# A graph network on one core: the row copies of the edge features moved into the first edge loop, on SyncE

## The chip, the cores and the metric

One core of a Trainium2 chip. The metric is the device time in microseconds of the whole kernel, the median of several runs; lower is better.

## The reference, cut to what matters

Two message-passing layers over 3125 nodes and 100,000 edges, each followed by a residual and a normalisation over the 160 features of a node. `src` and `dst` name an edge's two nodes, and `dst` is sorted in these inputs.

```
# layer 0
w    = silu(edge_attr_16 @ Wfc1/4) @ Wfc2/8          # 16 columns of each edge
e    = (x @ Wl1)[src]                                # gathered rows
mid  = products of w, e and edge_attr_4
agg  = segment_mean(mid, dst)
x    = layernorm(x + sc(x) + (agg @ Wa) * (agg @ Wl2))
# layer 1
w    = relu(edge_attr_64 @ W_fc1) @ W_fc2            # 64 columns of each edge
xs   = (x @ W_nl)[dst]
tp   = products of w, xs and edge_attr_3
agg  = segment_sum(tp, src) / 32
x    = layernorm(x + gate(agg @ W_out + skip(x)))
```

## The kernel before, in words

**Blocks and steps.** The nodes are cut into 25 blocks of 125. Layer 0 takes the edges in order of `dst`, in pieces of 256 that belong to one block each; two pieces make a step of 512 edges, and 208 steps make the first edge loop (`NSTEP`). Where a piece begins in the list of edges is looked up in a table (`start_i`, helper `piece`, line 397). A turn is eight steps (`UN`), written out one after the other; the helper `turns` (line 342) writes the first turn with fixed numbers and the others as a hardware loop.

**The ordered copies.** The loop does not read the inputs. It reads three tables in DRAM in order of the edges: `ord16` (16 columns), `ordE` (64 columns) and `ordM` (ten columns of numbers about an edge). Because a kernel must also be right for an unsorted `dst`, the tables are filled in two ways: first with the edges as they come, and then, only if the flag `flag_i` says that `dst` is unsorted, GpSimd rewrites all rows in order (lines 540 to 561). With these inputs the flag is 0, so the plain copies are what is used. The plain copies are DRAM to DRAM: `ord16` is one DMA of SyncE (line 450); `ordE` is two DMAs of GpSimd, the first 20,480 rows (line 533) and the rest (line 534). `ordM` is computed on the chip and stored by SyncE with eight DMAs (line 463). SyncE also stores the table of node rows in five DMAs (line 454), as ScalarE evicts them.

**What starts the loop.** SyncE waits for the four filling stores, for `ord16` and `ordM` together (`s_ident`), for the first part of `ordE` and for the tables (lines 467 to 471). DVE waits for `s_ident` as well before it clears the accumulator (lines 1425 to 1427, 1189), combines the counts that ScalarE made (line 942, combined from line 1122) and makes the tables of the second layer; then its edge loop begins. GpSimd waits for the table of node rows. In the loop, ahead of the sixth turn, SyncE waits for the rest of `ordE` (`midway`, line 349, given at line 489).

**A step of the first loop.** SyncE (`load_rows`, line 473) waits until the step seven back has its products (line 477), then for each of the two pieces looks up the start, loads the rows of `ord16` (line 480) and of `ordM` (line 481), and for the first piece copies the 64 columns from `ordE` into `rows1`, where the second layer will gather them (line 401); on every second step it also stores the loaded numbers of an earlier step there (line 405, after a wait, line 487). ScalarE does the second piece's share of these copies on its own queue. GpSimd (`gather_nodes`, line 568) waits for the loaded rows and for the products four steps back and issues four indirect DMAs (line 575), each of which gathers 128 node rows of 640 bytes. TensorE transposes the 16 columns, multiplies them through the two dense layers and scatters the products of the step before with a one-hot matrix; ScalarE evicts, activates and scales the gathered rows (line 912); DVE forms the products (lines 1258 to 1278) and adds the scattered sums to the accumulator (line 1208). When all 208 steps are through, GpSimd goes on with line 582, the finish of layer 0 follows, then a sort, the second edge loop and the finish of layer 1.

Of the kernel before, what the change touches and what calls it, by code (L numbers as in the profile page):

```python
# [5 lines left out]
F32 = mybir.dt.float32  # L6
I32 = mybir.dt.int32
BF16 = mybir.dt.bfloat16
ALU = mybir.AluOpType
# [4 lines left out]
E = 100000  # L14
# [10 lines left out]
STEP = T * TILE  # L25
# [7 lines left out]
UN = 8  # L33
SL = 4
WHOLE = tuple(n // UN for n in NSTEP)
# [29 lines left out]
N_W0, N_W = 14, 17  # L65
WIDE = 112
HALF = 12
FIRST = 5


def gnn_kernel(nc, x, src, dst, edge_attr_16, edge_attr_3, edge_attr_4, edge_attr_64, node_vec1,
               Wfc1, Wfc2, Wsc0, Wsc1, Wl1_0, Wl1_1, Wl2_s, Wl2_v, Wa,
               W_skip0, W_skip1, W_nl0, W_nl1, W_fc1, W_fc2, W_out_s, W_out_v, out):
    with ExitStack() as ctx:
        def sb(name, shape, dt=F32):
            return ctx.enter_context(nc.sbuf_tensor(name, shape, dt))

        def sem(name):
            return ctx.enter_context(nc.semaphore(name))
# [1 line left out]

        table = nc.dram_tensor("table0", (N, F), F32).ap()

        ord16 = nc.dram_tensor("ord16", (E + STEP, 16), F32).ap()
        ordM = nc.dram_tensor("ordM", (E + STEP, META), F32).ap()
        ordE = nc.dram_tensor("ordE", (E + STEP, 64), F32).ap()
        keyD = nc.dram_tensor("keyD", (7 * TILE, TILE), BF16).ap()
        rows1 = nc.dram_tensor("rows1", (NROW + TILE, ROW1), F32).ap()
        perm = nc.dram_tensor("perm", (BASE, 1), I32).ap()
# [48 lines left out]
        start_i = [sb(f"start_i{k}", [1, NPIECE[k]], I32) for k in range(2)]  # L138
        xoff_i = sb("xoff_i", [1, NPIECE[0]], I32)
        accoff_i = [sb(f"accoff_i{k}", [1, NPIECE[k]], I32) for k in range(2)]  # L140
        flag_i = sb("flag_i", [1, 1], I32)
        pow2 = sb("pow2", [128, 8])
        sgn = sb("sgn", [128, 7])

# [94 lines left out]
        banks = pw[:, :, :, :].rearrange("p b (h t) w -> p b h (t w)", h=2)  # L239
# [35 lines left out]
        s_tail = sem("s_tail")  # L275
        s_tailw = sem("s_tailw")
        s_ident = sem("s_ident")
        s_ident64 = [sem("s_ident640"), sem("s_ident641")]
        s_un_in = sem("s_un_in")
        s_un = [sem(f"s_un{n}") for n in range(3)]  # L280
        s_ordered = sem("s_ordered")
# [57 lines left out]
            for a, b in ((0, WIDE), (WIDE, EP)):  # L339
                eng.dma_start(to[a:b], frm[a:b]).then_inc(signal, 16)  # L340

        def turns(eng, k, body, after, midway=None):
            for u in range(UN):
                body(u, u, 0)
            if midway:
                with eng.Fori(1, FIRST) as i:
                    for u in range(UN):
                        body(i * UN + u, u, i)
                midway()
            with eng.Fori(FIRST if midway else 1, WHOLE[k]) as i:  # L350
                for u in range(UN):
                    body(i * UN + u, u, i)
            for s in range(WHOLE[k] * UN, NSTEP[k] + after):
                body(s, s % UN, s // UN)
# [57 lines left out]
        def _(sp):  # L412
# [34 lines left out]

            def same(frm, w):
                return frm.rearrange("(a r) w -> a (r w)", a=16).rearrange("a (b w) -> b a w", w=w)
            sp.dma_start(same(ord16[0:E, :], 1250), same(edge_attr_16, 1250)).then_inc(s_ident, 16)  # L450

            def store_table(g):
                sp.wait_ge(s_ev[0], 3 * GB * (g + 1))
# [12 lines left out]

            sp.wait_ge(s_tailw, 16 * 4)
            sp.wait_ge(s_ident, 16 * 9)
            sp.wait_ge(s_ident64[0], 16)
            sp.wait_ge(s_tabs, 1)  # L470
            sp.wait_ge(s_ordered, 1)

            def load_rows(s, u, turn):
# [11 lines left out]
                if u % 2 == 0 and not before(s, 2):  # L485
                    u2 = (u - 2) % UN
                    sp.wait_ge(rows_in[0][u2], (turn + (1 if u >= 2 else 0)) * 64)
                    put_meta(sp, s - 2, u2)
            turns(sp, 0, load_rows, 0, lambda: sp.wait_ge(s_ident64[1], 16))
            sp.wait_ge(rows_in[0][UN - 2], WHOLE[0] * 64)  # L490
            put_meta(sp, NSTEP[0] - 2, UN - 2)

# [30 lines left out]
        @block.gpsimd  # L523
        def _(pool):
            nc.gpsimd.iota(iota_i, [[1, max(NPIECE)]], base=0, channel_multiplier=0).then_inc(s_iota, 1)
            nc.gpsimd.iota(part_i[:, :], [[1, 1]], base=0, channel_multiplier=1).then_inc(s_iota, 1)

            def same(frm, a, w):
                return frm.rearrange("r w -> (r w)").rearrange("(a b w) -> b a w", a=a, w=w)
            first = FIRST * UN * STEP  # L530
            pool.wait_ge(s_x, 32)
            pool.wait_ge(s_e4, 32)
            pool.dma_start(same(ordE[0:first, :], 16, 1024), same(edge_attr_64[0:first, :], 16, 1024)).then_inc(s_ident64[0], 16)
            pool.dma_start(same(ordE[first:E, :], 70, 1136), same(edge_attr_64[first:E, :], 70, 1136)).then_inc(s_ident64[1], 16)

            pool.wait_ge(s_flag, 1)
            unsorted = pool.value_load(flag_i[0:1, 0:1], min_val=0, max_val=E)
            pool.wait_ge(s_posd, 1)

            with pool.If(unsorted != 0):  # L540
                pool.wait_ge(s_ident, 16 * 9)
                for n in range(2):
                    pool.wait_ge(s_ident64[n], 16)
                d16 = edge_attr_16.rearrange("(p c) f -> p (c f)", p=EP)
                d64 = edge_attr_64.rearrange("(p c) f -> p (c f)", p=EP)
                mm_ = meta.rearrange("p c m -> p (c m)")
                flat_in = "p c w -> p (c w)"
                with pool.Fori(0, EC // UC) as j:
                    pool.dma_start(in16.rearrange(flat_in), d16[:, bass.ds(j * (UC * 16), UC * 16)]).then_inc(s_un_in, 16)
                    pool.dma_start(in64.rearrange(flat_in), d64[:, bass.ds(j * (UC * 64), UC * 64)]).then_inc(s_un_in, 16)  # L550
                    pool.dma_start(inM.rearrange(flat_in), mm_[:, bass.ds(j * (UC * META), UC * META)]).then_inc(s_un_in, 16)
                    pool.dma_start(inat, dst_at[:, bass.ds(j * UC, UC)]).then_inc(s_un_in, 16)
                    pool.wait_ge(s_un_in, j * 64 + 64)
                    pool.sem_inc(passed[1], 1)
                    for c in range(UC):
                        to = bass.IndirectOffsetOnAxis(ap=inat[:, c:c + 1], axis=0)
                        pool.indirect_dma_start(ord16[0:E, :], to, in16[:, c, :], None).then_inc(s_un[0], 16)
                        pool.indirect_dma_start(ordE[0:E, :], to, in64[:, c, :], None).then_inc(s_un[1], 16)
                        pool.indirect_dma_start(ordM[0:E, :], to, inM[:, c, :], None).then_inc(s_un[2], 16)
                    for n in range(3):  # L560
                        pool.wait_ge(s_un[n], j * (16 * UC) + 16 * UC)
            pool.sem_inc(s_ordered, 1)

            pool.wait_ge(s_tabs, 1)
            pool.wait_ge(s_scaled, 2)
            pool.wait_ge(s_table, 16 * NG)

            def gather_nodes(s, u, turn):
                pool.wait_ge(rows_in[0][u], (turn + 1) * 64)
                if not before(s, SL):  # L570
                    pool.wait_ge(products[0], s * OPS[0] - (SL - 1) * OPS[0])
                pool.sem_inc(passed[1], 1)
                for t in range(T):
                    src_t = rowsM[:, u, t * META + 7:t * META + 8].bitcast(I32)
                    pool.indirect_dma_start(gath[:, u % SL, t * F:(t + 1) * F], None, table,  # L575
                                            bass.IndirectOffsetOnAxis(ap=src_t, axis=0)).then_inc(gathered[0][u % SL], 16)
            turns(pool, 0, gather_nodes, 0)


            pool.wait_ge(products[0], NSTEP[0] * OPS[0])  # L580
            pool.sem_inc(passed[1], 1)
            nc.gpsimd.iota(keys[0][:, 0:NSTEP[0] * T].bitcast(I32), [[TILE, NSTEP[0] * T]], base=-FILL,
                           channel_multiplier=1).then_inc(s_ppos, 1)
            pool.wait_ge(s_fin[0], NG * FIN[0])
            nc.gpsimd.memset(acc[:, :], 0.0).then_inc(s_clear, 1)

            pool.wait_ge(s_perm, 1)
            pool.dma_start(perm.rearrange("(p c) o -> p (c o)", p=128), perm_i).then_inc(s_permd, 16)  # L588


            pool.wait_ge(x_got, NSTEP[0])
            for b in range(XR):
                pool.wait_ge(x_put[b], 16 * (NSTEP[0] // XR))
            for h in range(2):
                pool.wait_ge(s_putE[h], 16 * NSTEP[0])
            for u in range(UN):
                pool.wait_ge(s_putM[u], 16 * WHOLE[0])

            def gather_rows(s, u, turn):
                pool.wait_ge(rows_in[1][u], (turn + 1) * 32)  # L600
                if not before(s, UN):
                    pool.wait_ge(products[1], s * OPS[1] - (UN - 1) * OPS[1])
                pool.sem_inc(passed[1], 1)
                for t in range(T):
                    pool.indirect_dma_start(gathered_rows(u)[:, t, :], None, rows1,  # L605
                                            bass.IndirectOffsetOnAxis(ap=idx[:, u, t:t + 1], axis=0)).then_inc(gathered[1][u], 16)
            turns(pool, 1, gather_rows, 0)
# [445 lines left out]
        def _(dve):  # L1053
# [84 lines left out]
            def tables(k):  # L1138
                n = NPIECE[k]
                dve.wait_ge(s_tot, k + 1)  # L1140
                if k == 0:
                    cp(flag_i[0:1, 0:1], banks[0:1, 0, 0, 430:431]).then_inc(s_flag, 1)
                link(cp(tot[:, k:k + 1], banks[0:NB, 0, k, 420:421]))
                link(ts(nst[:, k:k + 1], tot[:, k:k + 1], 1.0 / PIECE[k],
# [370 lines left out]
```

## Time and profile before

| | |
|---|---|
| median of 3 runs | 3137.44 us (3129.27 to 3138.11) |
| the profiled execution | 3134.2 us |
| its span, first to last instruction | 3132.5 us |
| TensorE busy | 2678.8 us, 86% of the span |
| DVE busy | 2602.7 us, 83% |
| GpSimd busy | 1719.8 us, 55% |
| ScalarE busy | 1717.4 us, 55% |
| first edge loop, first gather to last | 171 to 1274 us |

The profile calls the engines PE (TensorE, with PEld for its weight loads), DVE, ACT (ScalarE), POOL (GpSimd) and SP (SyncE); a "q" behind a name (SPq) marks what an engine's sequencer does, such as issuing a DMA. Busy times don't hold the issuing of DMAs by SyncE and ScalarE, nor register work; the issuing of gathers by GpSimd is held. An idle time stands with what ended it; "issue" means that the engine waited for nothing that the profile shows. An arrow reads "to <- from".

### The profile page before, as it was taken

The page shows a single profiled execution, that of the slowest core. Times are in us where ns is not written, and L with a number is a line of the kernel's source. Part 1 is how long each engine was busy: PE and PEld are TensorE (multiplying, and loading weights), DVE is VectorE, ACT ScalarE, POOL GpSimd, SP SyncE. Part 2 cuts the span into 40 slices and gives each one's busy share as a digit, 9 for nine tenths or more (in the row PEclk, how much of TensorE's full clock was granted, in tenths as well). Part 3 has the DMA queues.
Part 4 walks back from the last instruction along what each step waited for, and adds up shares of the span by engine and source line. Part 5 has one row for each costly group of instructions (what it writes and reads, how often), then busy time and mean ns, then how long its engine had stood idle before and what let it go on. Part 6 is the DMA issues. An engine that isn't in the chain of part 4 may idle for free. (4 is left out here: it accounts for less than half of the span.)

```text
span 3132.5 us, 64320 instructions
## 1 busy us (share of the span) xinstructions
PE 2678.8 (86%) x11384; PEld 1581.5 (50%) x11384; DVE 2602.7 (83%) x6057; ACT 1717.4 (55%) x5224; POOL 1719.8 (55%) x1675
## 2 busy tenths in 40 slices
PE   3479899989998988897777876999999999999986
PEld 1235454445545444585566653444444444444446
DVE  6079999999999998626867745999999999999975
ACT  3433333333333333222333335888888888888854
POOL 0067777777777777201000005777777777777730
PEclk9999999999999999856999998999999999999995
DMA  9956666666666666402889994333333333333340
GB/s 243 316 99 100 99 101 96 99 97 97 99 99 97 99 99 94 36 1 62 224 216 222 225 225 113 88 88 88 87 88 88 87 88 88 87 88 88 87 39 26
DMA packets 628729, 349.82 MB, mean 112 GB/s; under 512 B 437796, under 2 KB 567491, under 8 KB 628282
## 3 DMA queue, kind: packets, MB, share of 16 engines
q0 software_dynamic: 85808, 191.51, 28.8%
q1 hardware_dynamic: 320800, 74.69, 14.8%
q10 hardware_dynamic: 222048, 82.76, 10.4%
q8 instruction: 32, 0.52, 0.1%
q14 instruction: 41, 0.33, 0.0%
HBM read 269.80 MB, written 138.18 MB: 130 GB/s over the span
## 5 line engine op out<-in xcount | busy, mean ns | idle before, releaser
L623 PE MATMUL pa<-msg,hot 128*125 128x449 f32 (+1 forms) x3328 | 1432.5, 574 | 159.3 <-DVE msg L1278 103.6
L575 POOL DMA_INDIRECT ring<-table,ring x832 | 849.4, 1021 | 385.4 <-issue 210.2
L623 PEld LDWEIGHTS pa<-msg,hot 128*125 128x125 f32 x3328 | 601.5, 191 | 809.5 <-issue 686.4
L912 ACT ACTIVATE gsh<-ring 128x160 f32<-128x160 f32 x832 | 287.9, 417 | 516.5 <-DMA ring<-table,ring 438.9
L1208 DVE TENSOR_TENSOR acc<-acc,pa 125x449 f32 (+1 forms) x832 | 525.0, 631 | 11.2 <-PE pa L623 10.9
L605 POOL DMA_INDIRECT ring<-rows,idx x416 | 427.1, 1027 | 188.2 <-issue 188.2
L605 POOL DMA_INDIRECT x_all<-rows,idx x416 | 428.1, 1029 | 126.7 <-issue 125.8
L623 PE MATMUL pw<-fc,hT 64*128 64x192 f32 (+1 forms) x3328 | 431.8, 358 | 0.0
L623 PE MATMUL pw<-x_all,hot 125*128 x1664 | 333.1, 331 | 89.9 <-issue 75.9
L922 ACT ACTIVATE gsh<-x_all 128x160 f32<-128x160 f32 x1248 | 408.4, 421 | 0.1
L922 ACT ACTIVATE gsh<-ring 128x160 f32<-128x160 f32 x1248 | 408.4, 420 | 0.0
L623 PEld LDWEIGHTS pw<-x_all,hot 125*128 125x128 f32 x1664 | 247.7, 197 | 173.5 <-issue 172.8
L623 PEld LDWEIGHTS pw<-fc,hT 64*128 64x128 f32 x3328 | 296.8, 188 | 70.7 <-DVE msg L1299 65.2
L1017 ACT COPY msg<-pw 128x640 f32<-128x640 f32 x208 | 144.1, 693 | 272.4 <-PE pw L623 191.9
L623 PE MATMUL pz<-efT,fc 64*128 64x128 f32 (+1 forms) x1248 | 274.9, 328 | 1.4 <-ACT hT L905 1.3
L623 PEld LDWEIGHTS pz<-efT,fc 64*128 64x128 f32 (+1 forms) x1248 | 172.3, 190 | 93.4 <-issue 90.7
L588 POOL DMA_DIRECT2D perm<-gsh x1 | 0.6, 613 | 393.2 <-DVE gsh L1460 393.2
L1469 DVE TENSOR_SCALAR hot<-keyb,part 128x512 f32<-128x512 bf16 x208 | 100.8, 486 | 124.3 <-PE pw L623 72.4
L1275 DVE TENSOR_TENSOR msg<-tq,ring 128x768 f32<-128x768 f32 x208 | 198.0, 952 | 0.0
L1297 DVE TENSOR_TENSOR msg<-gsh,pw 128x768 f32<-128x768 f32 x208 | 195.9, 942 | 0.0
L1267 DVE TENSOR_TENSOR tq<-pw,ring 128x256 f32<-128x256 f32 x208 | 87.6, 421 | 87.3 <-ACT gsh L912 70.4
L895 ACT COPY efT<-pz 64x128 f32<-64x128 f32 x208 | 53.9, 259 | 165.2 <-issue 120.9
(234 smaller groups left out, 3285.7 us busy)
## 6 DMA issues: line engine op xcount, KB each, us to landing
rows<-msg ACTq DMA_DIRECT2D x208, 320.0 KB, 5.4
keyb<-keyD SPq DMA_DIRECT2D x104, 256.0 KB, 4.7
ordE<-in_edge_attr POOLq DMA_DIRECT2D x1, 19880.0 KB, 120.4
rows<-ordE SPq DMA_DIRECT2D x208, 64.0 KB
rows<-ordE ACTq DMA_DIRECT2D x208, 64.0 KB
ring<-table,ring POOLq DMA_INDIRECT x832
ring<-ord SPq DMA_DIRECT2D x416, 16.0 KB
ring<-ordM SPq DMA_DIRECT2D x416, 10.0 KB
```

The source lines that it names most:

```text
L575: pool.indirect_dma_start(gath[:, u % SL, t * F:(t + 1) * F], None, table, bass.IndirectOffsetOnAxis(ap=src_t, axis=0)).then_inc(gathered[ ...
L605: pool.indirect_dma_start(gathered_rows(u)[:, t, :], None, rows1, bass.IndirectOffsetOnAxis(ap=idx[:, u, t:t + 1], axis=0)).then_inc(gathe ...
L623: return nc.tensor.matmul(o, l, r, start=start, stop=stop)
L895: nc.scalar.copy(efT[0:S, b1, 0:128], pz[0:S, 0, 0:128]).then_inc(copied[k], 1)
L912: last = nc.scalar.activation(x_sh0[:, b2, t, :], gath[:, u2 % SL, t * F:(t + 1) * F], ACT.Copy, scale=rowsM[:, u2, t * META:t * META + 1])
L922: last = nc.scalar.activation(gsh[:, b2, t, m * F:(m + 1) * F], G2[:, t, X1:ROW1], ACT.Copy, scale=G2[:, t, SH1 + m:SH1 + m + 1])
L1017: nc.scalar.copy(xbuf[:, b, :, :], pw[:, s % 2, :, 0:F]).then_inc(x_out, 1)
L1208: tt(a, a, pa[0:BN, h if PARTS[k] == 2 else b, 0:mw], ALU.add).then_inc(added[k], 1)
L1267: tt(tq[:, :, :], Wt[:, :, 96:160], Gs, ALU.mult).then_inc(P, 1)
L1275: tt(Mv[:, :, :, 0:S], tqb, shs, ALU.mult).then_inc(P, 1)
L1297: tt(Mv[:, :, :, 0:S], X.rearrange("p t (m f) -> p t m f", m=3)[:, :, :, 0:S], Wt[:, :, S:2 * S].unsqueeze(2).to_broadcast([128, T, 3, S]) ...
L1469: ts(hot_all[:, b, :], keys_s, part[:, 0:1], None, ALU.is_equal).then_inc(hot_made, 1)
```

## The change

Before the loop only the first 5792 rows of `ordE` (GpSimd) and of `ord16` (SyncE) are copied. The other 94,208 rows are copied by SyncE in 23 groups of 4096 rows: one group at the head of each of the first 23 turns. A group is eight DMAs, four of 1024 rows of 64 columns (64 rows of 4 KB) and four of 1024 rows of 16 columns (16 rows of 4 KB). From the second group on, SyncE first waits until the group before has landed. The source address comes from the turn's number; the target address has a second register added, which moves the copies aside, behind the table, when `dst` is unsorted (a second number beside the flag, made by one more DVE operation). The DRAM tables are twice as long for that. The wait ahead of the sixth turn goes.

```diff
-FIRST = 5
+COPIED = 23
+FIRST = E - COPIED * 4096
...
-        ord16 = nc.dram_tensor("ord16", (E + STEP, 16), F32).ap()
+        ord16 = nc.dram_tensor("ord16", (2 * (E + STEP), 16), F32).ap()
...
-        ordE = nc.dram_tensor("ordE", (E + STEP, 64), F32).ap()
+        ordE = nc.dram_tensor("ordE", (2 * (E + STEP), 64), F32).ap()
...
-        def turns(eng, k, body, after, midway=None):
+        def turns(eng, k, body, after, copy=None):
+            if copy:
+                copy(0)
             for u in range(UN):
                 body(u, u, 0)
-            if midway:
-                with eng.Fori(1, FIRST) as i:
+            if copy:
+                with eng.Fori(1, COPIED) as i:
+                    copy(i)
                     for u in range(UN):
                         body(i * UN + u, u, i)
-                midway()
-            with eng.Fori(FIRST if midway else 1, WHOLE[k]) as i:
+                eng.wait_ge(s_more, 16 * 8 * COPIED)
+            with eng.Fori(COPIED if copy else 1, WHOLE[k]) as i:
                 for u in range(UN):
                     body(i * UN + u, u, i)
...
-            sp.dma_start(same(ord16[0:E, :], 1250), same(edge_attr_16, 1250)).then_inc(s_ident, 16)
+            sp.dma_start(same(ord16[0:FIRST, :], 1448), same(edge_attr_16[0:FIRST, :], 1448)).then_inc(s_ident, 16)
...
-            sp.wait_ge(s_ident64[0], 16)
+            sp.wait_ge(s_ident64, 16)
...
-            turns(sp, 0, load_rows, 0, lambda: sp.wait_ge(s_ident64[1], 16))
+            aside = sp.value_load(flag_i[0:1, 1:2], min_val=0, max_val=E + STEP)
+
+            def copy(i):
+                if not isinstance(i, int):
+                    sp.wait_ge(s_more, i * (16 * 8))
+                    sp.sem_inc(passed[0], 1)
+                for c in range(4):
+                    r = i * 4096 + (FIRST + c * 1024)
+                    for to, frm, n in ((ordE, edge_attr_64, 64), (ord16, edge_attr_16, 16)):
+                        sp.dma_start(to[bass.ds(r + aside, 1024), :].rearrange("(a r) w -> a (r w)", a=n),
+                                     frm[bass.ds(r, 1024), :].rearrange("(a r) w -> a (r w)", a=n)).then_inc(s_more, 16)
+            turns(sp, 0, load_rows, 0, copy)
...
-            first = FIRST * UN * STEP
             pool.wait_ge(s_x, 32)
             pool.wait_ge(s_e4, 32)
-            pool.dma_start(same(ordE[0:first, :], 16, 1024), same(edge_attr_64[0:first, :], 16, 1024)).then_inc(s_ident64[0], 16)
-            pool.dma_start(same(ordE[first:E, :], 70, 1136), same(edge_attr_64[first:E, :], 70, 1136)).then_inc(s_ident64[1], 16)
+            pool.dma_start(same(ordE[0:FIRST, :], 16, 1448), same(edge_attr_64[0:FIRST, :], 16, 1448)).then_inc(s_ident64, 16)
...
                 if k == 0:
+                    ts(flag_i[0:1, 1:2], banks[0:1, 0, 0, 430:431], 1.0, float(E + STEP), ALU.min, ALU.mult)
                     cp(flag_i[0:1, 0:1], banks[0:1, 0, 0, 430:431]).then_inc(s_flag, 1)
```

## Rows read from the trace of the kernel before

**Rows 1.** Windows: us and busy of each engine, then PEclk, DMA share, GB/s

```profile
36.00:112.00 76.00, 56.72 (x164) 35.35 (x164) 32.42 (x60) 31.29 (x128) 2.86 (x2) 1.00 1.00 312
...
171.00:1274.00 1103.00, 990.33 (x4322) 546.25 (x4322) 1011.32 (x2264) 416.17 (x1441) 849.40 (x832) 0.98 0.66 98
```

**Rows 2.** Groups by line, GpSimd: busy us, mean ns, idle before by what ended it

```profile
L575 POOL DMA_INDIRECT ring<-table,ring x832 | 849.4, 1021 | 385.4 <-issue 210.2 <-DMA ring<-ordM 132.5 <-DVE msg L1278 41.1
```

**Rows 3.** Timeline, GpSimd in the first loop: start us, us, idle before

```profile
171.39 1.02 POOL L575 DMA_INDIRECT ring<-table,ring  x1 [132.17 <-DMA ring<-ordM]
...
213.47 0.95 POOL L575 DMA_INDIRECT ring<-table,ring  x1 [0.30 <-issue]
...
1294.73 0.82 POOL L582 IOTA gsh<- 128x832 int32 x1 [20.71 <-DVE msg L1278]
```

**Rows 4.** Timeline, SyncE's DMA issues in the first loop

```profile
163.77 1.33 SPq L480 DMA_DIRECT2D ring<-ord  x1
...
169.37 0.35 SPq L480 DMA_DIRECT2D ring<-ord  x1
...
201.39 0.34 SPq L480 DMA_DIRECT2D ring<-ord  x1
...
443.74 0.35 SPq L480 DMA_DIRECT2D ring<-ord  x1
444.29 0.33 SPq L481 DMA_DIRECT2D ring<-ordM  x1
444.92 0.66 SPq L401 DMA_DIRECT2D rows<-ordE  x1
446.46 0.34 SPq L480 DMA_DIRECT2D ring<-ord  x1
...
447.63 0.42 SPq L405 DMA_DIRECT2D rows<-ring  x1
449.08 0.35 SPq L480 DMA_DIRECT2D ring<-ord  x1
...
483.67 0.35 SPq L480 DMA_DIRECT2D ring<-ord  x1
```

**Rows 5.** Waits of SyncE, whole span: us in total, times, longest

```profile
SPq L477 <- DVE msg L1278: 45.2, 71, 2.4
```

**Rows 6.** Timelines of ScalarE and DVE ahead of the first loop

```profile
111.38 0.34 ACT L980 ACTIVATE side<-pa,attr 125x96 f32<-125x96 f32 x1
...
126.40 0.19 ACT L942 ACTIVATION_READ_ACCUMULATOR xn<-hot,half 125x1 f32 x1
...
174.90 0.20 ACT L878 COPY gsh<-ring 128x4 f32<-128x4 f32 x1 [4.28 <-DMA ring<-ordM]
...
159.91 10.06 DVE L1189 MEMSET acc<- 125x12000 f32 x1 [85.46 <-issue]
170.00 0.17 DVE L1122 TENSOR_TENSOR cnt<-signs 125x13 f32<-125x13 f32 x1
```

**Rows 7.** DMA issues: count, KB each, us from issue to landing

```profile
ordE<-in_edge_attr POOLq DMA_DIRECT2D x1, 19880.0 KB, 120.4
...
ord<-in_edge_attr SPq DMA_DIRECT2D x1, 6250.0 KB
```

**Rows 8.** Single lines of SyncE: ns min/median/max of an issue, first and last start

```profile
L481 SPq DMA_DIRECT2D ring<-ordM x416: 332/333/1110, 165.3 to 1246.9; - x139
...
L405 SPq DMA_DIRECT2D rows<-ring x104: 405/420/677, 176.9 to 1247.5; - x104
...
L401 SPq DMA_DIRECT2D rows<-ordE x208: 608/647/1122, 165.8 to 1244.9; - x104
...
L450 SPq DMA_DIRECT2D ord<-in_edge_attr x1: 712/712/712, 36.9 to 36.9; - x1
...
L454 SPq DMA_DIRECT2D table<-xp x5: 290/3872/17938, 70.8 to 157.9; - x5
...
L463 SPq DMA_DIRECT2D ordM<-acc x8: 1400/2450/31282, 88.2 to 134.3; - x8
```

More of the change, by code:

```diff
@@ L140, in gnn_kernel @@
         accoff_i = [sb(f"accoff_i{k}", [1, NPIECE[k]], I32) for k in range(2)]
-        flag_i = sb("flag_i", [1, 1], I32)
+        flag_i = sb("flag_i", [1, 2], I32)
         pow2 = sb("pow2", [128, 8])
@@ L277, in gnn_kernel @@
         s_ident = sem("s_ident")
-        s_ident64 = [sem("s_ident640"), sem("s_ident641")]
+        s_ident64 = sem("s_ident64")
+        s_more = sem("s_more")
         s_un_in = sem("s_un_in")
@@ L541, in _ @@
                 pool.wait_ge(s_ident, 16 * 9)
-                for n in range(2):
-                    pool.wait_ge(s_ident64[n], 16)
+                pool.wait_ge(s_ident64, 16)
                 d16 = edge_attr_16.rearrange("(p c) f -> p (c f)", p=EP)
```

## The prediction

> **What bounds the kernel now.** I read the windows first: from 171 to 1274 us, the first edge loop, GpSimd is busy 849 of 1103 us and DVE 1011 [rows 1]. The busier engine is not the bound. The groups by line show why: the 832 gathers of line 575 take 1021 ns each, with idle time "issue" of 210 us and no wait on DVE longer than that same short gap, apart from 132.5 us before the first gather [rows 2]. So GpSimd issues gathers back to back, from 171.39 to 1274.02: 832 in 1102.6 us, 1.325 us each, 5.30 a step of four, 42.4 a turn of eight steps [rows 3]. DVE waits for that.
>
> SyncE is almost as full. Turns of line 350 begin at 443.74 and 483.67 with no wait between: 39.93 us for eight steps [rows 4]. In the whole loop it waits for products (line 477) only 45.2 us, 71 times [rows 5], over 200 steps. Its room is 42.4 - 39.9 = 2.5 us a turn. It begins the ninth step 12.1 us ahead of GpSimd's gathers of that step (201.39, 213.47) [rows 3, 4]. Rows must be ahead by some 5.5 us: step 1 starts at 169.37 and its last load is seen by ACT at 174.90 [rows 4, 6].
>
> Before the loop, the chain goes through the copies. DMA engines are busy 1.00 of the time from 36 to 112 us [rows 1]; the large feature copy lands 120.4 us after its issue, the 16-column copy is 6250 KB on SyncE's queue, issued at 36.9, ahead of the stores [rows 7, 8]. Behind it the stores of lines 454 and 463 take up to 17.9 and 31.3 us to issue [rows 8], so SyncE starts its loads at 163.77, not at 112. DVE stands 85.46 us before the memset at 159.91; ACT made its last count at 126.59 [rows 6].
>
> **The change, part by part.**
>
> Start. The copies before the loop shrink to 5792 rows of 320 bytes, 1.9 of 32 MB. Those counts end then whatever the copies do, since the engines' own chain sets them; DVE's combining of them, at 170.00 now [rows 6], can follow at 126.6: a gain of 43.4 us at most. DVE's clear of 10.1 us needs the stores of line 463: issued from 88.2 as now, their 3.9 MB need 25 us at 312 GB/s of reading and writing, so the clear is done by 123 and hidden [rows 1, 6, 7, 8]. SyncE is freer too: the last eviction ends at 111.72 [rows 6], a table store costs about 0.3 (its shortest, 290 ns) [rows 8], and register loads about 0.9, as the gap before a step's second half [rows 4]: 113.0.
>
> The removed second copy is one issue fewer on GpSimd, which then waits 132 us anyway [rows 2, 3]: nothing. One more DVE operation, on a single number, lies on the start chain: no more than the 0.17 us of the 125x13 at 170.00 [rows 6], left out. No gather moves.
>
> Copies. Each turn SyncE issues eight more DMAs and one wait. No row shows such a copy in the loop. Nearest is line 401, DRAM to DRAM with an address from a register on both sides: 647 ns, after 0.30 us of register work [rows 4, 8]. The other DRAM to DRAM issue of SyncE, line 450, took 712 ns with fixed addresses, so it isn't the registers that make line 401 longer than the 333 to 420 of lines 480, 481 and 405 [rows 4, 8]. Cheapest bound: line 481's 333 after 0.20, 0.53 each; dearest: its longest, 1110, 1.31 each [rows 4, 8]. An added issue can't give time back, so there is no bound below that. I take line 401, 0.95 each, because both of its ends are DRAM. The wait with its count costs 0.15: the gap before a step's first load is 1.03, before its second half, which has no waits, 0.88 [rows 4]. So X = 8 x 0.95 + 0.15 = 7.7 us a turn, between 4.4 and 10.6. The room is 2.5.
>
> What is queued behind: everything SyncE loads for the next steps, which GpSimd, PE and ACT wait for. The lead of 12.1 - 5.5 = 6.6 us at the ninth step is eaten in the first two turns. The new wait on the copies of the turn before is reached some 40 us after their issue. They need: 2 x 1.31 MB at the 312 GB/s of 36 to 112 us [rows 1] = 8.4 us of all engines, or 25 us at the 0.34 that the loop leaves free. The wait ends at once. DMA engines would be at 0.66 x 42.4/47.6 + 8.4/47.6 = 0.76: not the bound. Rows that land late behind the copies cost SyncE nothing until line 487 waits for them two steps (9.5 us) later; that cover is thin, and the range has it.
>
> Sum. SyncE starts at 113.0 + X (the first copy); eight steps as now, 37.6 (163.77 to 201.39); 22 turns of 39.92 + X; GpSimd starts the 185th step 5.5 later; from there it is the slower one again, 24 steps x 5.30 = 127.2; then 20.7 until DVE's last product, as now (1274.02 to 1294.73) [rows 3, 4]. Together 113.0 + 37.6 + 878.2 + 5.5 + 127.2 + 20.7 + 23X = 1182.2 + 23X, against 1294.7: -112.5 + 23X. X = 7.7 gives +64.6 us. The span of 3132.5 becomes 3197.1 and the profiled execution's 3134.2 becomes 3198.8; the median of the runs is 3.2 us above that execution, a tenth of a per cent. I write 3199. What follows the loop is untouched.
>
> **The rivals.**
>
> SyncE's issues are cheap (faster). The place is the same queue in each turn; the price is X, and it decides at 4.9: below, the kernel gains. At line 481's 0.53, X = 4.4: 11 us less, 3123. Below 3.0 GpSimd stays the bound and the whole start is kept: 3134.2 - 43.4 = 3091. For it: three of SyncE's four kinds of DMA in the loop issue in 333 to 420 ns, and a copy has few, long rows. Against: both DRAM to DRAM rows are over 600. The Trainium skill (DMA: Bandwidth & Descriptors, Issuing engines are not separate DMA queues) says that the sequencer's time to initiate a DMA is usually small relative to the DMA itself; by that rule the copies would move into the loop for nothing and 3091 would stand. The rows disagree: 7.7 us of issue a turn stand against 8.4 us of moving. Chance 0.12; another 0.06 that X lies near 4.9.
>
> Issues stall behind the copies (much slower). Before the loop SyncE's issues took up to 31.3 us with a large copy ahead in its queue [rows 8]. If the loads after each group wait like that for a part of the copies' 8.4 to 25 us, X is 10.6 to 15: at 11, +140, 3275. For it: the loop's DMA engines are 0.66 busy already. Against: 320 rows of 4 KB a turn (four times 64 + 16) are a small queue beside the 1280 pieces of 5000 bytes of line 450. The Trainium skill (Perfetto Trace Analysis, DMA Instruction — HWDGE) counts in an issue's reported time the wait for the descriptor generator, and has the buffer of descriptors fill up; the long rows of lines 454 and 463 agree. Chance 0.12.
>
> The start isn't released: something else than the copies holds the stores, and SyncE starts near 164 as now. Then the loss stands without the gain: 3199 + 43 = 3242. The idle rows before 163.77 name only DMA. Chance 0.03.
>
> **How the numbers follow.** The forecast, SyncE as the new bound with X from 5.9 (line 405's 420 ns and 0.30) to 9.5, has 0.67. Of this kernel a measurement can tell about 0.3%, 9.4 us, from no change: X from 4.5 to 5.3. Faster 0.12, same 0.06, slower 0.67 + 0.12 + 0.03 = 0.82. The range runs from X = 4.4 to X = 10.6: 3134.2 - 11 = 3123 to 3134.2 + 131 = 3265; each side leaves out about 0.09.
>
> **What would show it.** Right: ACT's first load of the loop near 127 instead of 170; rows for eight copies at the head of each SyncE turn at about 0.65 us each, 23 groups; turns of SyncE near 47.6 us; the waits of line 477 almost gone; GpSimd's gathers no longer back to back but waiting for row loads; DMA share near 0.76; DVE's last product near 1359. Wrong: gathers still back to back at 42.4 a turn (the issues were cheap), SyncE turns over 50 us (they stall), or a loop that still starts near 170.

## The result, and the profile after

The changed kernel takes 3197.57 us (median of 4 runs, 3195.82 to 3199.32) against 3135.4 us for the kernel before, measured beside it: a ratio of 1.0201, with an interval of 1.0183 to 1.0219. The profiled execution took 3196.53 us, its span 3194.8.

First the start and the turns, on the timeline of SyncE's DMA issues (start us, length us; a row "x3" joins three issues that follow on each other). Lines have moved: 454, 463, 480, 481, 401, 405 of before are 459, 468, 485, 486, 406, 410; the copies are line 503.

```profile
71.69 10.61 SPq L459 DMA_DIRECT2D table<-xp  x2
82.42 21.60 SPq L468 DMA_DIRECT2D ordM<-acc  x8
104.06 10.81 SPq L459 DMA_DIRECT2D table<-xp  x3
117.01 1.47 SPq L503 DMA_DIRECT2D ordE<-in_edge_attr  x1
...
124.82 0.39 SPq L485 DMA_DIRECT2D ring<-ord  x1
...
159.79 0.61 SPq L503 DMA_DIRECT2D ordE<-in_edge_attr  x1
160.71 0.55 SPq L503 DMA_DIRECT2D ord<-in_edge_attr  x1
...
165.78 0.53 SPq L503 DMA_DIRECT2D ord<-in_edge_attr  x1
167.43 0.35 SPq L485 DMA_DIRECT2D ring<-ord  x1
...
208.12 0.59 SPq L503 DMA_DIRECT2D ordE<-in_edge_attr  x1
...
1157.56 0.35 SPq L485 DMA_DIRECT2D ring<-ord  x1
...
1197.31 0.34 SPq L485 DMA_DIRECT2D ring<-ord  x1
```

SyncE issues its first load at 124.82 instead of 163.77 [rows 4]: 39 us gained. Then each turn opens with eight copies: 7.64 us lie between the first copy (159.79) and the first load (167.43), in which SyncE loads nothing. From 167.43 to 1157.56 there are 21 turns, 47.15 us each, against 39.93 [rows 4]; the turn from 1157.56 to 1197.31, at the end of which no copy stands, takes 39.75. Lines 486 and 406 beside the copies take no longer than they took [rows 8], as the single lines show (ns: shortest, median, longest):

```profile
L503 SPq DMA_DIRECT2D ordE<-in_edge_attr x92: 523/527/1474, 117.0 to 1155.1; - x92
...
L503 SPq DMA_DIRECT2D ord<-in_edge_attr x92: 192/526/554, 118.7 to 1155.9; - x92
...
L486 SPq DMA_DIRECT2D ring<-ordM x416: 332/333/1170, 125.4 to 1316.6; - x139
...
L406 SPq DMA_DIRECT2D rows<-ordE x208: 591/626/665, 126.0 to 1314.6; - x104
...
L459 SPq DMA_DIRECT2D table<-xp x5: 272/2263/4209, 71.7 to 112.6; - x5
```

A copy of 64 columns and one of 16, a quarter of its bytes, both take 0.53 us to issue. GpSimd now follows SyncE: its timeline (start, length, idle before and what ended it) at the heads of two turns, and its end.

```profile
503.79 0.94 POOL L588 DMA_INDIRECT ring<-table,ring  x1 [3.27 <-DMA ring<-ordM]
505.04 0.94 POOL L588 DMA_INDIRECT ring<-table,ring  x1 [0.30 <-issue]
...
551.33 0.94 POOL L588 DMA_INDIRECT ring<-table,ring  x1 [3.57 <-DMA ring<-ordM]
...
1356.16 0.82 POOL L595 IOTA gsh<- 128x832 int32 x1 [21.80 <-DVE msg L1292]
```

In 21 turns its first gather waits for the loaded rows, 1.6 to 4.7 us each time; here 47.54 us lie from one such wait to the next. SyncE's load of that step stands at 498.18: a lead of 5.6 us, where it was 12.1 at the ninth step before [rows 3, 4]. The group by line (busy us, mean ns, idle before by what ended it) sums this up:

```profile
L588 POOL DMA_INDIRECT ring<-table,ring x832 | 855.6, 1028 | 442.0 <-issue 291.6 <-DMA ring<-ordM 81.7 <-DVE msg L1283 22.2
```

A gather takes what it took, but 81.7 us in 44 waits now end with a row load. Of the 132.5 us of before [rows 2], 132.17 were the one wait ahead of the first gather [rows 3], so in the loop this kind of wait is new. (The wait ahead of the first gather, 93.77 us now, stands under "issue" in this row.) SyncE's waits on the products, 45.2 us before [rows 5], are gone from its list of waits. The last idle row puts the loop's end at 1356.16 instead of 1294.73 [rows 3], 61.4 us later, of the 62.3 us between the two spans. The rest is untouched.

The windows (us and busy time of PE, PEld, DVE, ACT and POOL, then granted clock, DMA share, GB/s), beside [rows 1]:

```profile
36.00:112.00 76.00, 56.71 (x164) 35.35 (x164) 33.29 (x61) 29.92 (x124) 0.70 (x1) 1.00 0.43 95
...
171.00:1274.00 1103.00, 949.71 (x3988) 526.03 (x3987) 936.43 (x2088) 381.27 (x1327) 778.23 (x756) 0.92 0.62 114
```

Ahead of the loop the DMA engines are no longer full (0.43). In the loop they move 114 GB/s instead of 98 and are busy for less of the time, 0.62. No engine in the row is fuller than before: the bound is in SyncE's issues, which the row doesn't count.

### The profile page after: what moved, and what is told of

Read it like the earlier page. It is cut to its first block and busy times, and to the rows that moved or that the text cites. A ratio compares the mean times of both kernels' runs of the same rounds, so it can differ in the third digit from the quotient of the medians.

```text
span 3194.8 us, 65117 instructions
## 1 busy us (share of the span) xinstructions
PE 2725.3 (85%) x11384; PEld 1609.8 (50%) x11384; DVE 2605.8 (82%) x6058; ACT 1716.7 (54%) x5224; POOL 1724.3 (54%) x1674
## 5 line engine op out<-in xcount | busy, mean ns | idle before, releaser
L636 PE MATMUL pw<-fc,hT 64*128 64x192 f32 (+1 forms) x3328 | 450.4, 369 | 0.0
L636 PEld LDWEIGHTS pw<-fc,hT 64*128 64x128 f32 x3328 | 310.8, 195 | 71.4 <-DVE msg L1313 64.6
L636 PE MATMUL pz<-efT,fc 64*128 64x128 f32 (+1 forms) x1248 | 283.9, 337 | 2.0 <-ACT hT L918 1.3
L891 ACT COPY gsh<-ring 128x4 f32 (+1 forms) x208 | 40.7, 196 | 415.9 <-DMA ring<-ordM 415.9
L636 PEld LDWEIGHTS pz<-efT,fc 64*128 64x128 f32 (+1 forms) x1248 | 180.9, 199 | 68.6 <-issue 61.9
```

Of the source, the lines that this page charges most:

```text
L636: return nc.tensor.matmul(o, l, r, start=start, stop=stop)
```

## The experiments

The theory: the time on SyncE's queue sets the time, 0.85 us for each copy that stands in it. The main rival: the bytes that now move during the loop, or their contention with the gathers, hold the rows up. A ratio is to the kernel before, on the same chip. "Head" is the time from the first copy of a turn to its first load, "turn" the mean of the 21 turns from the second, "end" where DVE's last product ends, all from the timelines of the one profiled execution; time and ratio are from all runs. The kernel before takes 3135 to 3157 us on the chips used, so kernels are compared by their ratios.

| kernel | head us | turn us | end us | time us | ratio (interval) |
|---|---|---|---|---|---|
| the change | 7.6 | 47.15 | 1356.0 | 3197.57 | 1.0201 (1.0183 to 1.0219) |
| two copies a turn | 2.5 | 42.50 | 1258.1 | 3115.01 | 0.9888 (0.9857 to 0.9920) |
| four copies a turn | 4.3 | 43.52 | 1278.4 | 3130.05 | 0.9934 (0.9911 to 0.9957) |
| extra copies, small | 7.6 | 47.22 | 1409.5 | 3256.51 | 1.0327 (1.0294 to 1.0360) |
| extra copies, full | 7.6 | 47.18 | 1407.3 | 3260.21 | 1.0340 (1.0307 to 1.0373) |
| extra copies, none | - | 41.96 | 1301.4 | 3153.49 | 1.0000 (0.9982 to 1.0017) |
| extra from SBUF | 5.4 | 44.96 | 1358.2 | 3202.70 | 1.0149 (1.0121 to 1.0177) |
| extra at fixed addresses | 6.2 | 45.41 | 1366.5 | 3216.99 | 1.0205 (1.0174 to 1.0236) |
| stores to ScalarE | 7.6 | 44.12 | 1289.9 | 3146.44 | 0.9958 (0.9942 to 0.9973) |
| two copies, stores to ScalarE | 2.5 | 42.30 | 1262.4 | 3109.98 | 0.9859 (0.9841 to 0.9877) |
| copies spread over steps | - | 47.41 | 1366.0 | 3220.66 | 1.0194 (1.0173 to 1.0216) |

**Fewer, larger copies.** The same bytes in two copies of 4096 rows, and in four of 2048.

```diff
-                for c in range(4):
-                    r = i * 4096 + (FIRST + c * 1024)
+                for c in range(1):
+                    r = i * 4096 + (FIRST + c * 4096)
...
-                        sp.dma_start(to[bass.ds(r + aside, 1024), :] ...
+                        sp.dma_start(to[bass.ds(r + aside, 4096), :] ...
```

> Same bytes in the loop, but each group is two DMAs of 4096 rows instead of eight. Theory (the number of issues on SyncE's queue sets the turn): eight issues add 7.3 us to a turn, 0.83 each and some 0.7 for the wait and the turn's head, so two add 2.3 and a SyncE turn takes 42.1 us, under GpSimd's 42.4. GpSimd is the bound again and the earlier start is kept: 3135 - 41 = 3094 (3088 to 3106), gathers back to back. Rival (the copies' bytes in the loop cost the time, by contention or by delaying loads in the queue): the bytes are all there, so 3180 to 3200.

> Each group is four DMAs of 2048 rows. Theory: 4.0 us a turn, SyncE turns of 43.9 us, the bound by little; 3121 (3105 to 3135). Rival (bytes): 3180 to 3200, as with eight.

Both beat the kernel before, by 35 and 20 us where 41 and 14 were expected. With two, the timeline of SyncE shows two issues of nearly the length that they had with 1024 rows, and then the loads:

```profile
453.54 0.59 SPq L503 DMA_DIRECT2D ordE<-in_edge_attr  x1
454.43 0.55 SPq L503 DMA_DIRECT2D ord<-in_edge_attr  x1
456.07 0.35 SPq L485 DMA_DIRECT2D ring<-ord  x1
```

GpSimd's gathers follow on each other again: of their idle time only 5.2 us end with a row load.

```profile
L588 POOL DMA_INDIRECT ring<-table,ring x832 | 851.6, 1024 | 349.6 <-issue 302.5 <-DVE msg L1292 33.2 <-DMA ring<-ordM 5.2
```

From eight to two the ratio falls from 1.0201 to 0.9888, some 3% of the time, and the bytes are the same: the rival falls.

**Extra copies, small, full and none.** Everything is copied ahead of the loop as before (and waited for there), and SyncE issues eight more copies a turn to a place that nothing reads: of 64 rows, or of 1024. For that the second register always points behind the table, a line that is not shown here. The third kernel has neither these copies nor their waits.

```diff
-            sp.dma_start(same(ord16[0:FIRST, :], 1448), ...
+            sp.dma_start(same(ord16[0:E, :], 1250), ...
...
-                        sp.dma_start(to[bass.ds(r + aside, 1024), :] ...
+                        sp.dma_start(to[bass.ds(r + aside, 64), :] ...
```

> All rows are copied ahead of the loop as in the kernel before; on top, each of the first 23 turns issues eight copies of only 64 rows (80 KB a turn) to a place that nothing reads. The start gain is gone, the issues are there. Theory: turns of 47 us from a start at 164 us: 3135 + 105 = 3240 (3225 to 3255). Rival (bytes): the bytes are a sixteenth, so 3135 to 3145.

> As the run with eight small extra copies, but each of the eight has its full 1024 rows, again to a place that nothing reads. Theory: the same as with small ones within 8 us, 3240, since only the issues count. Rival (bytes): 60 us or more above the run with small ones.

> As the kernel with eight small extra copies a turn, but without these copies and their waits: everything is copied ahead of the loop, as in the kernel before, and only the doubled places in DRAM and the split of the loop at turn 23 are left of the change. Theory (the eight issues a turn are all that made the kernel with extra copies slower): ratio to the kernel before 0.997 to 1.003, SyncE's turn about 40 and its waits on the products back in the list. Rival (the new layout or the split of the loop costs something by itself): 1.006 or more.

Sixteen times the bytes change neither the turn nor the time: the intervals overlap. Where 105 us more than the kernel before were expected, it is 107 and 110. The issue row of the small ones and that of the full ones have the same median:

```profile
L503 SPq DMA_DIRECT2D ordE<-in_edge_attr x92: 518/527/1037, 167.4 to 1206.2; - x92
```

```profile
L503 SPq DMA_DIRECT2D ordE<-in_edge_attr x92: 251/527/720, 166.7 to 1205.3; - x92
```

Without the copies the time is that of the kernel before, so the longer tables in DRAM and the split of the loop cost nothing that can be told. The turn is 41.96 us, not the 40 expected, because SyncE is held back by the products again, as in [rows 5] (us, times, longest):

```profile
SPq L481 <- DVE msg L1286: 58.1, 82, 2.1
```

**What an issue is made of.** The eight small extra DMAs from a constant tile in SBUF (each of 128 rows), and at addresses that are the same in each turn. The edits shown are against the kernel with small extra copies.

```diff
-                        sp.dma_start(to[bass.ds(r + aside, 64), :] ..., frm[bass.ds(r, 64), :] ...
+                        sp.dma_start(to[bass.ds(r + aside, 128), :], ones[:, 0:n]).then_inc(s_more, 16)
```

```diff
-                    r = i * 4096 + (FIRST + c * 1024)
+                    r = FIRST + c * 1024
...
-                        sp.dma_start(to[bass.ds(r + aside, 64), :] ...
+                        sp.dma_start(to[bass.ds(r + (E + STEP), 64), :] ...
```

> Everything copied ahead of the loop, as in the kernel before, and eight more DMAs a turn at the turn's head, from a constant tile in SBUF to a place that nothing reads. Theory (a DMA with DRAM at both ends is what takes 0.53 us to issue; those with SBUF at one end take 0.33 to 0.42): eight issues cost about 5.4 us a turn instead of 7.6, ratio about 1.018, some 40 to 45 us less than the kernel with eight small extra copies (1.0327). Rival (any DMA with a computed address costs the same here): 1.030 to 1.035.

> As the kernel with eight small extra copies a turn to an unread place, but at constant addresses, the same in every turn, so that no register is worked out for them. Theory (of the 7.6 us a turn 8 x 0.527 = 4.2 us are the issues, and some 0.31 us between two copies is the working out of addresses): the issues stay at 0.527 us, the gaps go, first copy to first load falls to 4.5 to 5.3 us, turn 44 to 44.8, ratio to the kernel before 1.012 to 1.018. Rival (the gap between issues belongs to the queue and not to the addresses): 7.6 us and a ratio of 1.030 to 1.035 as with computed addresses.

From SBUF (the first row below) an issue takes 332 ns instead of 527, as the theory had it, and the gain was somewhat larger than expected (1.0149, for about 1.018). At fixed addresses (the second) the expectation missed: the gaps went, but the issue itself grew to 590 ns, and the ratio is 1.0205 instead of 1.012 to 1.018.

```profile
L503 SPq DMA_DIRECT2D ordE<-ones x92: 332/332/2064, 165.3 to 1154.8; - x92
```

```profile
L503 SPq DMA_DIRECT2D ordE<-in_edge_attr x92: 582/590/2672, 162.8 to 1164.0; - x92
```

On their timelines eight such issues begin 0.556 us apart from SBUF (478.57 to 482.46, seven steps) and 0.634 at fixed addresses (436.25 to 440.69), against 0.856 in the changed kernel (159.79 to 165.78). Taking eight of these distances from each turn leaves 40.5, 40.3 and 40.3 us: the distance accounts for the turn in all three. Neither the issue nor the gap alone does.

**Relief elsewhere on the queue.** The eight copies stay, but the four stores a turn of line 410 go to ScalarE; then the same with two copies.

```diff
-                if u % 2 == 0 and not before(s, 2):
-                    u2 = (u - 2) % UN
-                    sp.wait_ge(rows_in[0][u2], (turn + (1 if u >= 2 else 0)) * 64)
-                    put_meta(sp, s - 2, u2)
...
-                            if u % 2 == 1:
-                                put_meta(act, s, u)
+                            put_meta(act, s, u)
```

> The changed kernel with the four stores of gathered rows a turn that SyncE issues (line 410) handed to ScalarE, which already issues the other four; the eight copies a turn stay. Theory (time on SyncE's queue sets the time): SyncE's turn falls from 47.05 us by four stores of about 0.42 us and their register work and waits, some 2.9 us, to about 44.1; over 25 turns some 65 us, so about 3130 to 3145, ratio to the kernel before 0.995 to 1.003. Rival (the bytes copied during the loop, or their contention with the gathers, set the time): the bytes are the same, so 3180 to 3200 as the changed kernel, ratio 1.015 to 1.02.

> The copies in two DMAs of 4096 rows a turn and the four stores handed to ScalarE. Theory: with two copies a turn SyncE's turn (41.7 to 43) is already level with GpSimd's gathers (about 42), so taking another 2.9 us from SyncE gives almost nothing more: ratio 0.985 to 0.99, within 10 us of the kernel with two copies (0.9888); SyncE's waits on the products come back in the list of waits. Rival (SyncE still holds the loop there): 20 us or more faster than the kernel with two copies, ratio 0.982 or lower.

Four issues fewer take 3.03 us off the turn and the loss with it, though no byte of the copies has gone: it is SyncE's whole queue that counts, not the copies as such. The Trainium skill (Perfetto Trace Analysis, DMA Optimizations) says that balancing DMAs over the engines that can issue them may help where the generation of descriptors is the bottleneck. These runs agree, in that a part of the issues moved to another engine took the ratio from 1.0201 to 0.9958. With two copies the same move gives almost nothing more (0.9859, with an interval that overlaps the 0.9888's), since GpSimd's gathers hold the loop there; SyncE has waits again:

```profile
SPq L482 <- DVE msg L1285: 87.3, 112, 4.1
```

This is the lowest ratio measured, though it can't be told from that of two copies alone.

**The same issues elsewhere in the turn.** Two copies behind the loads of each of the first four steps.

```diff
+            def load_and_copy(s, u, turn):
+                load_rows(s, u, turn)
+                if u < 4 and not (isinstance(turn, int) and turn >= COPIED):
+                    r = turn * 4096 + (FIRST + u * 1024)
...
-            turns(sp, 0, load_rows, 0, copy)
+            turns(sp, 0, load_and_copy, 0, copy, load_rows)
```

> The same eight copies of 1024 rows a turn, but two behind the loads of each of the first four steps instead of eight at the turn's head. Theory (the sum of SyncE's issues sets the turn, wherever they stand): turn about 47, 3185 to 3205, ratio 1.015 to 1.022. Rival (the block of eight at the turn's head delays the next step's loads beyond what the steps before have put in hand): faster than the changed kernel by 20 us or more, ratio 1.012 or lower.

The time is that of the change. That the copies stand in a block is not what costs.

## Why the prediction came out, and where it did not

**The bound.** The step on which all hangs, that SyncE's 2.5 us of room a turn are less than eight issues and that it takes over from GpSimd, holds: the turn is 47.15 us (predicted 47.6), the waits on products are gone, the smallest lead is 5.6 (5.5), the loop ends at 1356 (1359).

**The start.** The gain is there: DVE's clear stands at 113.46 instead of 159.91 [rows 6], ScalarE's first load of the loop at 129.49 instead of 170.42 (the 174.90 in [rows 6] is its second), near the 127 that was named. The first two rows are of the changed kernel, the third is of the kernel before.

```profile
113.46 10.06 DVE L1203 MEMSET acc<- 125x12000 f32 x1 [38.14 <-issue]
```

```profile
129.49 0.20 ACT L891 COPY gsh<-ring 128x4 f32<-128x4 f32 x1 [2.04 <-DMA ring<-ordM]
```

```profile
170.42 0.20 ACT L878 COPY gsh<-ring 128x4 f32<-128x4 f32 x1 [43.83 <-DMA ring<-ordM]
```

That the clear ended at 123.5, as forecast, is partly luck: the stores that it needs were issued from 82.42, not 88.2, and it began 31 us after that instead of 25.

SyncE's own start was mis-sized: 117.01, not 113.0. The last eviction ended at 112.58, 0.9 later than before. I gave the last table store its shortest issue, 0.3 us. It began at 112.6 and the three end at 114.87, so it took 2.3; the register loads took 2.1 instead of 0.9.

**X.** Measured 7.2 (47.15 less 39.93), sized 7.7. Two terms are off in opposite directions: line 401's 647 ns was too dear by 0.12 a copy, 0.96 a turn, as these took 527; the register work and the wait were too cheap, 0.33 instead of 0.30 between copies and about 0.4 instead of 0.15 around them. The choice of a DRAM to DRAM row over the 333 ns of line 481 is what the experiment from SBUF bears out.

**The sum.** Against its terms: first load 4.1 later (124.82 for 120.7); the first eight steps and 22 turns 12.7 shorter (1072.5 us to the 185th step at 1197.31, for 1085.2); the lead there 9.6 (the gather begins at 1206.92) instead of 5.5, 4.1 more; the last 24 steps and the tail 1.3 more. The net is -3.1 us at the loop's end. So the closeness of the total is partly luck: errors that cancel.

**DMA share: this step failed.** I named 0.76, the row says 0.62. I doubled the copies' bytes against a rate that already counts each byte once: the copies and stores ahead of the loop in the kernel before, 32 + 3.9 MB, at 312 GB/s [rows 1] fill about the 120 us that they took [rows 7] when counted once. By that rate the 8.4 us are 4.2, here and among the rivals, and the share comes to 0.68. The gathers also took less of the engines' time. Queue by queue in the window 500 to 900 us (packets, MB, share of the 16 engines), first before, then after:

```profile
q0 software_dynamic: 14480, 24.69, 39.2%
q1 hardware_dynamic: 83813, 9.33, 19.1%
```

```profile
q0 software_dynamic: 12987, 22.17, 29.9%
q1 hardware_dynamic: 78960, 18.99, 25.4%
```

GpSimd's queue (q0) falls by a quarter in time for a tenth fewer bytes, which outweighs what SyncE's queue (q1) gains. Nor is there one price for the copies' bytes. With two copies a turn, which move the same bytes, the share in that window is 0.84 (the column before GB/s), where the kernel before has 0.67 and the changed kernel 0.63:

```profile
500.00:900.00 400.00, 366.13 (x1593) 201.48 (x1594) 371.79 (x833) 150.94 (x525) 308.27 (x302) 0.97 0.67 98
```

```profile
500.00:900.00 400.00, 340.21 (x1422) 189.53 (x1423) 331.66 (x743) 136.81 (x476) 281.47 (x272) 0.91 0.63 115
```

```profile
500.00:900.00 400.00, 360.71 (x1557) 198.98 (x1557) 365.93 (x820) 152.18 (x525) 304.71 (x298) 0.96 0.84 128
```

What sets the share stays open. The time didn't hang on this step: the conclusion from it, that the engines are not the bound, stands even at 0.84, where a gather takes 1024 ns (1021 in the kernel before), and the new wait at the turn's head ended at once, as it is in no list of waits.

**The rivals.** Cheap issues: not at eight. But its price for that case, 3091 when X is below 3, is nearly what two copies show: 0.9888 times 3135.4 is 3100, and 0.9859 times it, with the stores moved too, is 3091. With the bytes cut to a sixteenth, eight issues a turn still cost 107 us (3256.51 against 3149.94 beside it). The Trainium skill (DMA: Bandwidth & Descriptors, Issuing engines are not separate DMA queues) calls the time to initiate a DMA usually small relative to the DMA itself. These runs disagree: the eight small copies take 7.6 us of SyncE's turn, while their 80 KB would move in an estimated 0.3 us at the 312 GB/s of [rows 1]. Stalls behind the copies: not seen, loads keep their 333 ns and the turn its 47. A start that isn't released: excluded by the first load at 124.82.

## What to carry to other kernels

Before a transfer is moved into a loop, write down how full the issuing queue is: the length of a turn less the queue's waits, which no engine's busy time shows. Price the move by the number of DMAs times the distance between two issues there, not by bytes; merge them until the sum fits the room, or give another engine part of the queue. Here eight a turn lost 2% and the same bytes in two gained 1.1%.

## What was not expected of the hardware

- The size hardly matters for an issue: 16 pieces of 1 KB and 64 pieces of 4 KB took 527 ns, 128 pieces 559 and 256 pieces 588 (medians of the 64-column copies).
- A copy with constant addresses took longer to issue, 590 ns against 527, and followed the one before within 0.04 us instead of 0.33. Why the time moves from the gap into the issue, and where the 0.22 us that are saved come from, stays open.
- The gathers' packets took 1.35% of the engines' time per MB in the window above, after 1.59% before, though more bytes moved beside them. With two copies a turn they are back at 40.2% for 24.58 MB, 1.64% per MB. The cause stays open.
- TensorE's granted clock averaged 0.92 of full speed in the loop, between its levels of 1.2 and 2.4 GHz, after 0.98 [rows 1]. TensorE was busy for less of the time, 950 us instead of 990, and GpSimd waited for row loads, so nothing here puts time down to the clock; no run varies it by itself.
